# Right side of a blocked triangular solve added at eviction, a router row moved ahead in its queue, and K transposes moved to the end of each row

**Profiler page.** One profiled execution on the slowest core, in us unless ns is written; L12 is line 12 of the kernel. 1 busy time (PEld: TensorE's weight loads), 2 busy tenths in 40 slices (PEclk: granted clock), 3 DMA queues, 4 the chain that ended last, 5 costly groups with the idle time before them and its releaser, 6 DMA issues.

```text
span 1826.7 us, 23971 instructions; the slowest of 8 cores (1815.8 to 1826.7 us)
## 1 busy us (share of the span) xinstructions
PE 1635.2 (90%) x8376; PEld 792.1 (43%) x8376; DVE 892.2 (49%) x1663; ACT 713.7 (39%) x1092; POOL 191.1 (10%) x243
## 2 busy tenths in 40 slices
PE   0999999953899996999999999989999998499997
PEld 0444444422544443545554544534444443354443
DVE  3899998798112227256442523532223555621122
ACT  4899999258332123402323412421111114724210
POOL 2222222110200014000000000000010000100002
PEclk9999999985899997999999999999999999599999
DMA  9876776565576659910100015165266000475256
GB/s 275 248 257 229 244 234 178 100 112 142 103 108 105 106 128 200 242 27 1 47 1 27 21 44 95 47 111 86 47 110 121 1 1 32 142 212 91 48 92 92
DMA packets 70643, 205.75 MB, mean 113 GB/s; under 512 B 4288, under 2 KB 4352, under 8 KB 70528
## 3 DMA queue, kind: packets, MB, share of 16 engines
q0 software_dynamic: 39424, 93.86, 30.2%
q1 hardware_dynamic: 31104, 110.38, 18.1%
HBM read 229.12 MB, written 33.82 MB: 144 GB/s over the span
## 4 chain that ended last, share of the span: by engine, by line
PE 69%; ACT 10%; DMA 6%; DVE 6%; issue 3%; ACTq 3%; DVEq 1%; SPq 1%; POOL 0%; POOLq 0%
PE v_h1ps L1108 12%; PE v_h2ps L1122 11%; PE mlp_a L1902 6%; PE mlp_a L1890 5%; ACT scr_s L464 4%; ACT scr_s L459 3%; PE ab_bank L1623 3%; PE ab_bank L1630 3%; PE mlp_a L1917 3%; PE ab_big L1604 3%; PE mlp_r L1917 3%; PE ab_bank L1678 3%; PE ab_bank L1573 3%; DMA ring<-x_all 2%; PE ab_bank L1753 2%
## 5 line engine op out<-in xcount | busy, mean ns | idle before, releaser
L1108 PE MATMUL v_h1ps<-m_sel_fm,m_w 128*128 128x512 bf16 (+1 forms) x1152 | 228.1, 359 | 2.2 <-DVE m_sel_fm L1006 2.2
L548 PE MATMUL yps<-ring,diag 128*128 128x512 f32 x448 | 202.2, 604 | 26.3 <-POOL diag L424 26.3
L1122 PE MATMUL v_h2ps<-m_w,m_h1q 128*128 128x512 bf16 x1024 | 222.3, 379 | 0.0
L1049 ACT ACTIVATE m_h1q<-v_h1ps,fb_s 128x512 bf16<-128x512 f32 (+1 forms) x144 | 92.0, 640 | 283.2 <-PE v_h1ps L1108 283.1
L1024 DVE SCALAR_TENSOR_TENSOR m_acc<-v_h2ps,w_sel,m_acc 128x512 f32<-128x512 f32 x96 | 72.0, 751 | 257.6 <-PE v_h2ps L1122 200.0
L1108 PEld LDWEIGHTS v_h1ps<-m_sel_fm,m_w 128*128 128x128 bf16 x1152 | 113.6, 99 | 112.2 <-issue 2.7
L632 DVE SCALAR_TENSOR_TENSOR scr_v<-ring,wvs_bc 128x1024 bf16<-128x1024 f32 x128 | 153.2, 1216 | 0.5 <-issue 0.5
L1122 PEld LDWEIGHTS v_h2ps<-m_w,m_h1q 128*128 128x128 bf16 x1024 | 100.2, 98 | 120.8
L1863 ACT ACTIVATE gate_prod<-mlp_a 128x512 bf16<-128x512 f32 x64 | 38.2, 597 | 271.1 <-PE mlp_a L1890 270.9
L548 PEld LDWEIGHTS yps<-ring,diag 128*128 128x128 f32 x448 | 83.7, 192 | 122.8 <-issue 122.8
L1902 PE MATMUL mlp_a<-xln_fm,wu_buf 128*128 128x512 bf16 x512 | 114.2, 384 | 5.0 <-DVE gate_prod L1826 5.0
(11 more groups left out here) (294 smaller groups left out, 2227.3 us busy)
## 6 DMA issues: line engine op xcount, KB each, us to landing
ring<-x_all SPq DMA_DIRECT2D x64, 1024.0 KB, 8.5
m_w<-fW POOLq DMA_DIRECT2D x16, 2048.0 KB, 16.2
sel_dram<-m_xn SPq DMA_DIRECT2D x32, 264.0 KB, 3.0
y_dram<-x_tok SPq DMA_DIRECT2D x4, 2048.0 KB, 26.0
x_tok<-y_dram SPq DMA_DIRECT2D x16, 512.0 KB, 5.3
x_tok<-y_dram POOLq DMA_DIRECT2D x16, 512.0 KB, 5.4
out<-x_tok SPq DMA_DIRECT2D x4, 2048.0 KB, 16.5
x_tok<-x_all POOLq DMA_DIRECT2D x14, 512.0 KB, 6.7
```

The costliest lines, as they stand in the source:

```text
L548: ii = t.matmul(yps[tt % 2][:, h * 512:(h + 1) * 512], lhsT=diag_of(n), rhs=x_tile(n)[:, h * 512:(h + 1) * 512], start=(n % B == 0), stop= ...
L1049: s.activation(out=h1q[:, ft * D + r0:ft * D + r0 + w], in_=h1ps[n % 4][:, 0:w], func=AF.Gelu_apprx_tanh, bias=fb1_s[:, q * 8 + ft:q * 8 + ...
L1108: ii = t.matmul(h1ps[n % 4][:, 0:w], lhsT=w1[:, dt * D + ft * P:dt * D + (ft + 1) * P], rhs=sel_fm[:, dt * D + r0:dt * D + r0 + w], start= ...
L1122: ii = t.matmul(h2ps[m % 4][:, :], lhsT=h1q[:, ff * D + rt * P:ff * D + (rt + 1) * P], rhs=w2[:, ff * D + h * 512:ff * D + (h + 1) * 512], ...
```

**Timings so far.**

| what | value |
|---|---|
| time, median of 3 runs (range) | 1829.42 us (1826.53 to 1829.64) |
| the profiled execution's own time | 1828.48 us |
| its span on the slowest core (core 5; the others from 1815.8) | 1826.7 us |
| TensorE matmul busy (PE) | 1635.2 us, 90% |
| VectorE busy (DVE) | 892.2 us, 49% |
| ScalarE busy (ACT) | 713.7 us, 39% |
| chain that ended last | PE 69%, ACT 10%, DMA 6%, DVE 6% |
| solve, 968 to 1204 us: PE busy | 223.87 of 236 us |
| start of the MLP, 1204 to 1240 us: PE busy | 30.74 of 36 us |

**Computes.**

```python
def _delta_scan(q, k, v, beta):
    def step(S, inp):
        q_t, k_t, v_t, b_t = inp
        Sk = jnp.einsum('bij,bj->bi', S, k_t)
        S = S + b_t[:, None, None] * (v_t - Sk)[:, :, None] * k_t[:, None, :]
        o_t = jnp.einsum('bij,bj->bi', S, q_t)
        return (S, o_t)
...
x = x + attn_out @ Wo
h2 = _rmsnorm(x, norm2_w)
mlp = jax.nn.silu(h2 @ w_gate) * (h2 @ w_up) @ w_down
return x + mlp
...
scores = jnp.einsum('bsd,d->bs', hidden_states, w_router)   # T = 2048, D = 1024
```

**Change tried.** The minus identity and its 32 matmuls are taken out. The output weights are scaled by minus one as well as by the gate, so that the right side arrives with the sign that the solve needs. VectorE evicts both banks of a row and adds the right side, which lies in SBUF; ScalarE no longer takes part in this eviction. Row 0 has no such eviction at all. The transposes of K follow the tiles of their row rather than lead them. The load of the router row is issued before the load of the down weights.

```diff
-    c['nident16'] = (-np.eye(P, dtype=np.float32)).astype(BF)
...
             if i < SROWS:
-                lst = [('k', I, i)] + lst
+                lst = lst + [('k', I, i)]
             if i == SROWS - 1:
-                lst = lst + [('s', h, c) for h in range(2) for c in range(ND)]
+                lst = [lst[0], lst[2], lst[1]] + [('s', h, c) for h in range(2) for c in range(ND)]
...
                 ii = v.tensor_scalar(out=bwo[:, dt * D:(dt + 1) * D], in0=bwo[:, dt * D:(dt + 1) * D], scalar1=ab_asig[:, dt:dt + 1],
-                                     scalar2=None, op0=ALU.mult)
+                                     scalar2=-1.0, op0=ALU.mult, op1=ALU.mult)
...
             for i in range(NT):
-                v.wait_ge(sem(V + 'wmm0'), at(V + 'wmm0', i + 1))
-                v.tensor_copy(u_tok[:, i * D:i * D + 512], w_ps(i, 0)[:, :]).then_inc(sem(V + 'wev0'), 1)
+                if i >= 1:
+                    for h in range(2):
+                        v.wait_ge(sem(V + f'wmm{h}'), at(V + f'wmm{h}', i))
+                        uh = u_tok[:, i * D + h * 512:i * D + (h + 1) * 512]
+                        v.tensor_tensor(out=uh, in0=w_ps(i, h)[:, :], in1=uh, op=ALU.add).then_inc(sem(V + f'wev{h}'), 1)
...
             for i in range(NT):
-                s.wait_ge(sem(V + 'wmm1'), at(V + 'wmm1', i + 1))
-                s.activation(out=u_tok[:, i * D + 512:(i + 1) * D], in_=w_ps(i, 1)[:, :], func=AF.Identity).then_inc(sem(V + 'wev1'), 1)
                 lst = row_tiles(i)
...
                 for kind, I, j in lst[2:]:
+                    if kind == 'k':
+                        k_tok_evict(I, j)
                     if kind == 'g':
...
-                    ii = t.matmul(w_ps(i, h)[:, :], lhsT=cS['nident16'][:, :], rhs=u_tok[:, i * D + h * 512:i * D + (h + 1) * 512],
-                                  start=True, stop=i == 0)
                     if i >= SROWS:
...
                             ii = t.matmul(w_ps(i, h)[:, :], lhsT=fm_tile(k_fm, i, c), rhs=s_st[:, c * D + h * 512:c * D + (h + 1) * 512],
-                                          start=False, stop=i == SROWS and c == ND - 1)
-                    if i % SROWS == 0:
+                                          start=c == 0, stop=i == SROWS and c == ND - 1)
+                    if i == SROWS:
                         ii.then_inc(sem(V + f'wmm{h}'), 1)
...
             def u_solve(i):
                 for h in range(2):
-                    t.wait_ge(sem(V + f'wev{h}'), at(V + f'wev{h}', i + 1))
+                    if i >= 1:
+                        t.wait_ge(sem(V + f'wev{h}'), at(V + f'wev{h}', i))
...
             t.wait_ge(sem(V + 'MT'), at(V + 'MT', 1))
-            w_first(0)
             for i in range(NT):
...
             g.wait_ge(sem(V + 'omm'), at(V + 'omm', NT))
+            g.dma_start(out=r_bcs[1][:, :], in_=wD['f_router'][0, :].partition_broadcast(P)).then_inc(sem('v1_ldr'), 16)
             load_down(0)
             g.wait_ge(sem(V + 'm_ms'), at(V + 'm_ms', 5))
             g.tensor_tensor(out=ab_rstd[:, NT - 1:NT], in0=ab_ms[:, NT - 1:NT], in1=half1[:, :], op=ALU.pow).then_inc(sem(V + 'm_pow'), 1)
-            g.dma_start(out=r_bcs[1][:, :], in_=wD['f_router'][0, :].partition_broadcast(P)).then_inc(sem('v1_ldr'), 16)
```

More of the change, by code:

```diff
@@ L110 @@
     [('ab_tev1', 32)],
[L111 to L114, removed]
+    [('ab_wmm0', 15)],
+    [('ab_wmm1', 15)],
+    [('ab_wev0', 15)],
+    [('ab_wev1', 15)],
     [('ab_umm0', 16)],
@@ L187 @@
     [('v0_ldb2', 16), ('v1_ldb2', 16)],
-    [('ld_c', 240)],
+    [('ld_c', 224)],
     [('ld_fb1', 16)],
@@ L1724, in w_first @@
                         t.matmul(w_ps(i, h)[:, :], lhsT=g_tile(I, j)[:, il * P:(il + 1) * P],
-                                 rhs=u_tok[:, j * D + h * 512:j * D + (h + 1) * 512], start=False, stop=False)
+                                 rhs=u_tok[:, j * D + h * 512:j * D + (h + 1) * 512], start=j == 0, stop=False)
             def w_last(i):
@@ L1732, in w_last @@
                     t.matmul(w_ps(i, h)[:, :], lhsT=g_tile(I, j)[:, il * P:(il + 1) * P],
-                             rhs=u_tok[:, j * D + h * 512:j * D + (h + 1) * 512], start=False, stop=True).then_inc(sem(V + f'wmm{h}'), 1)
+                             rhs=u_tok[:, j * D + h * 512:j * D + (h + 1) * 512], start=j == 0, stop=True).then_inc(sem(V + f'wmm{h}'), 1)
             def u_solve(i):
                 for h in range(2):
-                    t.wait_ge(sem(V + f'wev{h}'), at(V + f'wev{h}', i + 1))
+                    if i >= 1:
+                        t.wait_ge(sem(V + f'wev{h}'), at(V + f'wev{h}', i))
                     t.matmul(w_ps(i, h)[:, :], lhsT=inv_mt[:, i * P:(i + 1) * P], rhs=u_tok[:, i * D + h * 512:i * D + (h + 1) * 512],
```

**After the run.** The edit saved 0.81% of the run time.

The changed kernel is faster: the ratio to the kernel before is 0.9919, 95% interval 0.9903 to 0.9935. On 1829.5 us that is 14.8 us less (11.9 to 17.7), about 1814.7 us; 8.9 us were forecast. (Some executions of both kernels were disturbed in the clock of one die; the ratio leaves them out.)

The account below looks back on a forecast made before the run. TensorE was taken to bound the solve, busy almost without a break in fixed order. The terms 6.7 + 2.7 - 0.5 gave 8.9 us gained, so 1820.5 us was predicted, with a range of 1816.5 to 1825 us.

Parts of the forecast that it names:

- The removed matmuls: In the solve: 32 minus-identity matmuls at 0.217 us are worth 6.9 us; one returns nothing, so 6.7 us are left.
- VectorE's doubled eviction: In the solve's rows: both evictions on VectorE take about 1.4 us instead of 0.7, covered by other TensorE work.
- The K transposes: In the solve: 2.6 us and most of 1.2 us of waits go, about 0.9 us each come in four rows; no net gain.
- The scaling with a second factor, the way to a slower kernel: Output weights' scaling takes 1.2 us, not 476 ns, eight times before TensorE (+6 us); with late row tiles 1830.5 us; slower: 0.02.
- The router row: At the MLP's start: issued first, the row lands long before and 2.7 us are gained; centring keeps TensorE waiting some 2.3 us.
- the charge for a late tile: In the solve: 0.5 us allowed for a late tile, taken off the gain.

**Why the prediction was right and where it was wrong.**

The direction was right and the size was not: 8.9 us were forecast, and 14.8 us (11.9 to 17.7) measured; a second measurement on another chip gave 13.2 us. The gain has two causes, both in TensorE's time: 32 matmuls that are gone from the solve, and a stall at the start of the MLP that had cost TensorE its idle time and then its clock. On the slowest core of each profile the solve fell from 231.1 to 223.2 us, 7.9 us, and the start of the MLP, from the first gate matmul to the first down matmul, from 36.5 to 31.1 us, 5.4 us. With 1.3 us lost ahead of them and 0.8 us won behind them, that is the whole 12.8 us between the two spans (1826.7 and 1813.9). The forecast had 6.2 us for the first stretch (6.7 less 0.5) and 2.7 us for the second; so the second lacked 2.7 us and the first 1.7.

**The removed matmuls: right.** The step was that TensorE bounds the solve, that 32 matmuls at 0.217 us are worth 6.9 us, and that one of them stands ahead of a wait and returns nothing. With the addition at eviction alone the solve was 6.6 us shorter in the mean of the cores, and the kernel took 0.9954 of the time before; TensorE's wait for the state's last eviction grew from 0.7 to 0.9 us, which is the one matmul that returned nothing.

**VectorE's doubled eviction: right that it is covered, wrong to charge 0.5 us.** The adding eviction takes 684 ns a bank, about as long as the copy (686 ns), and TensorE waits for none of them on any core of the changed kernel: two tiles or the output of the row before run meanwhile.

**The K transposes: nearly right.** The step was that their waits only change place, for no net gain. With that move alone the solve was 0.7 us shorter and the kernel's time was not told from the time before (0.9985 to 1.0003): 2.6 us of waits went, 2.2 us came in other places. The forecast's estimate of 0.9 us for each of four new waits was 0.75 us (3.0 us for the four).

**The scaling with a second factor, the way to a slower kernel: it did not happen.** The forecast put the scaling at 1.2 us there, and no row showed that figure; it took 478 ns instead of 476.

**The router row: the mechanism right, the size wrong, and this is the step that failed.** The forecast said: VectorE stands 2.71 us for the row, so 2.7 us are gained. The row did land early and the idle of TensorE fell from 5.00 to 1.85 us on the slowest cores of the two profiles (by the forecast 2.3 us were to be left). What the forecast put at nothing was the clock, and it stood in the very row it read: 48 matmuls behind the idle in 12.75 us, where 48 at 0.217 us are 10.4. The granted clock of TensorE had fallen to 0.50, which is 1.2 GHz, during the idle, and cost 2.2 us more. So the end of the stall was worth 3.15 + 2.2 = 5.4 us on the slowest core, not 2.7.

That the idle itself costs the clock is shown: the changed kernel with three reductions more on VectorE, which held TensorE back for 3.35 us more with all transfers in the same order, had the clock at 0.50 behind an idle of 5.2 us on every core, needed 36.4 to 37.4 us at the MLP's start instead of 31.1, and gave back 5 to 6 us. The page "TensorE: Matmul & The Clock Gate" of the Trainium skill (Part 1, What's actually happening) gives this clock gate two states, 1.2 and 2.4 GHz, and says that none between was seen in the kernels measured there. The trace agrees: the granted clock here is 0.50 or 1.00 in every profile, and a mean at another value spans a change.

**The slowest core counts.** Before the change the row landed 13.3 to 15.8 us after its issue, behind two megabytes of down weights in the same queue, and the idle ranged from 2.45 to 5.0 us from core to core. Issued first it landed within 6.6 us on every core, and all cores needed 31.1 us. The metric takes the slowest core, so it gained 5.4 us at the MLP's start where the mean of the cores gained 4.1. The page "DMA: Bandwidth & Descriptors" of the Trainium skill (Two DMAs through the same engine are not ordered) says that within one queue of one DMA engine descriptors start in order but are pipelined. The landings here agree: before, the row landed after the down weights on all eight cores (on the slowest, the weights at 1219.4 us and the row at 1220.7), and issued first it landed before them on all eight.

**The parts act on each other at the MLP's start.** By time alone this does not show: the addition, the K transposes and the router row, each alone, were worth 8.4, 1.1 and 2.9 us, 12.4 in all, against 14.8 and 13.2 for the whole change, with intervals of 1.6 to 3.2 us to either side. That of the row alone runs from 0.4 us lost to 6.0 us gained, so its 2.9 us do not confirm the 2.7 of the forecast. The profiles show it: with the row alone the idle left was 2.20 us, and on five of eight cores the clock still fell. In the changed kernel it is 1.85 us and the clock fell on none, in two profiles of eight cores. Taking the row's place away from the changed kernel cost 7.9 us by the ratios (0.9928 to 0.9971, the second known to 0.003), of which 5.2 us are seen at the MLP's start of the slowest core. The 0.35 us between the two idles go with the addition at eviction: VectorE's eviction of the two tiles starts 0.72 us after the first transpose on all 40 cores of the five profiles with the addition, and 1.07 us after it on all 24 cores without it, where the transposes that it waits for run alike. So the addition is worth something at the MLP's start too, which the forecast did not have. Why it starts earlier was not found, nor was it tried whether those 0.35 us alone decide the clock. Of the measured 14.8 us the two stretches explain 13.3 on the profiled cores; the rest is inside the interval. Of the 1.7 us that the forecast lacked in the solve, 0.5 are the charge for a late tile and 0.7 the K transposes; the rest was not traced, and the solve differs by more between the cores of one profile (222.2 to 224.8 us after the change).

**What to carry to other kernels.**

When an idle of TensorE goes, read the duration of the matmuls behind it too: where the same group has two durations, the granted clock of the stretch tells whether the clock fell, and the idle was then worth more than its length here. A small load that a later step needs early belongs ahead of a large one that is needed late, when both share a queue; look at every core, since the slowest one sets the time. In an engine with a fixed order and no slack, matmuls that only add a term can go to the eviction, if work behind them covers the evictions, now two on one engine.

**What the runs showed of the hardware.**

Across the profiles of both kernels and of the six runs, TensorE's clock behind this one idle went so: on 21 of 21 cores that idled 1.85 to 1.89 us it stayed at full, on 14 that idled 2.2 to 2.8 us it fell on eight, and on 29 of 29 that idled 3.14 us or more it fell. The loss hardly grew with the idle: 7.48 us of idle was followed by 48 matmuls in 12.58 us and 3.36 us by 13.31, instead of 10.52. The same fall showed in the solve: with the addition alone, two cores lost 1.6 us in its first 15 us, at a mean granted clock of 0.89, where other cores of the same profile, with the same instructions and waits there, kept 1.00.

The addition of a bf16 operand from SBUF to 128x512 floats in PSUM on VectorE took 684 ns, and the plain copy that it replaces 686 ns.
